# Starting the expert stage of a ViT block from early counts, inside the attention block

## The diff under test

- The expert pipeline is part of the attention's block. Its steps 0 to 5 stand at the ends of the attention's steps 41 to 46, behind their own work on VectorE, ScalarE and TensorE; the rest follows without a meeting of the engines.
- At the attention's step 25 an early plan counts the full slots that the first 25 triples' rows fill, and makes a table of 16 of them. These are the first 16 slots. The other 76 come from a second table, which is made from the final counts in expert steps 6 to 10. Padding is written by SyncE behind the loads of the first 16 slots.
- The expert stage's tiles are cut from `hnT`, its PSUM banks are dealt out anew, and the rings grow: 16 slots of loaded rows for 8, 8 of output rows for 4. The peeled part is 28 steps for 8, the loop 4 rounds of 16 steps for 10 of 8.
- The last batches of triples are 3, 3, 3 for 3, 3, 2, 1. The attention's pipeline has 47 steps for 48.

```diff
-BATCH_SIZES = [2, 3, 5, 5, 5, 5, 5, 4, 3, 3, 2, 1]
+BATCH_SIZES = [2, 3, 5, 5, 5, 5, 5, 4, 3, 3, 3]
+EARLY_BATCH = 5
+EARLY_SLOTS = 16
-SLOT_UNROLL = 8
-RUN = SLOT_UNROLL + 2
-WORDS = SLOTS - RUN + 1
-OUT_RING = 4
+SLOT_UNROLL = 16
+LATER = SLOTS - EARLY_SLOTS
+RUN = 10
+WORDS = LATER - RUN + 1
+OUT_RING = 8
...
-        STEPS = TRIPLES + 5
+        STEPS = TRIPLES + 4
+        COUNT_AT = sum(BATCH_SIZES[:EARLY_BATCH + 1]) + 4
+        COLUMNS_AT, ROW_AT, TABLE_AT, SHARES_AT = COUNT_AT + 1, COUNT_AT + 2, COUNT_AT + 3, COUNT_AT + 6
+        EXPERTS_AT = TRIPLES - 2
...
-                plan.sync(sp)
+                load_rows = experts.loader(sp)
+                sp.wait_ge(plan.s_early, 1)
+                sp.wait_ge(s_xhi, experts.over)
+                sp.wait_ge(s_xlo, experts.over)
+                for b in range(EARLY_BATCH - 3, EARLY_BATCH + 1):
+                    sp.wait_ge(s_sc[b % 4], scattered(b))
+                for j in range(EARLY_SLOTS):
+                    load_rows(0, j)
+                plan.fill(sp)
+                for b in range(len(BATCHES) - 4, len(BATCHES)):
+                    sp.wait_ge(s_sc[b % 4], scattered(b))
+                experts.load_later(sp, load_rows)
...
-                for r in range(4):
-                    pool.wait_ge(s_sc[r], scattered(max(b for b in range(len(BATCHES)) if b % 4 == r)))
+                experts.gpsimd(pool)
...
-                plan.scalar(act)
+                    if n >= EXPERTS_AT:
+                        experts.peeled(experts_step, n - EXPERTS_AT)
+                experts.rest(act, experts_step, STEPS - EXPERTS_AT)
...
+                    if n == TABLE_AT:
+                        plan.early_table(dve)
...
-                dve.wait_ge(s_placed, len(BATCHES))
-                plan.vector(dve)
+                    if n == COUNT_AT:
+                        plan.early_count(dve, kept.run[(EARLY_BATCH + 1) % 2][0:SLOTS, :])
+                    if n == COLUMNS_AT:
+                        plan.early_columns(dve)
+                    if n == SHARES_AT:
+                        plan.early_shares(dve)
+                    if n >= EXPERTS_AT:
+                        experts.peeled(experts_step, n - EXPERTS_AT)
+                experts.rest(dve, experts_step, STEPS - EXPERTS_AT)
...
-                plan.tensor(pe)
+                    if n == ROW_AT:
+                        plan.early_row_of_columns(pe)
+                    if n >= EXPERTS_AT:
+                        experts.peeled(experts_step, n - EXPERTS_AT)
+                experts.rest(pe, experts_step, STEPS - EXPERTS_AT, load_words)
...
+class Experts:
+    LAST = 4
+    PEEL = 28
+    COUNT, JUMPS, COLUMNS, ROW, WORDS_AT = 6, 7, 8, 9, 10
...
+        self.over = -(-used // TRIPLE)
+        b = kept.banks
+        self.t_ps, self.up_ps, self.down_ps = b[0:2], [(b[2], b[3]), (b[4], b[6])], (b[5], b[7])
...
+    def peeled(self, step, n):
+        step(0, n, lambda lag: n >= lag)
+
+    def rest(self, eng, step, first, round_begins=lambda i: None):
+        for n in range(first, self.PEEL):
+            self.peeled(step, n)
+        loops = (SLOTS - self.PEEL) // SLOT_UNROLL
+        with eng.Fori(0, loops) as i:
+            round_begins(i)
+            for j in range(self.PEEL, self.PEEL + SLOT_UNROLL):
+                step(i, j, lambda lag: True)
+        for n in range(self.PEEL + SLOT_UNROLL * loops, SLOTS + self.LAST):
+            step(loops, n - SLOT_UNROLL * loops, lambda lag, n=n: n - lag < SLOTS)
...
+        def step(i, j, live):                       # VectorE
+            peeled = isinstance(i, int) and i == 0
+            if live(0):
+                normalise(i, j)
+            if live(1):
+                low(i, j - 1)
+            if peeled and j == self.COUNT:
+                plan.count(dve, last_run)
+            if peeled and j == self.JUMPS:
+                plan.jumps(dve)
+            if peeled and j == self.COLUMNS:
+                plan.later_columns(dve)
+            if live(3):
+                gelu_low(i, j - 3)
+            if peeled and j == self.ROW:
+                plan.later_table(dve)
+            if live(4):
+                finish(i, j - 4)
+            if peeled and j == self.WORDS_AT:
+                plan.words(dve)
...
+        def expert_of(i, j):                        # TensorE
+            if isinstance(i, int):
+                return self.expert(pe, SLOT_UNROLL * i + j)
+            half, k = divmod(j - self.PEEL + self.LAST, 8)
+            if half == 2 or half == 1 and k < 2:
+                half, k = half - 1, k + 8
+            return (words[half] >> 3 * k) & (EXPERTS - 1)
```

More of the change, by code:

```diff
@@ L727, in _, with attention @@
                         transposes(k - 3)
-def attention(nc, kept, hnT, ffn, plan, a):
+def attention(nc, kept, hnT, ffn, plan, experts, a):
     with ExitStack() as ctx:
@@ L1343, in _ @@
                             pe.wait_ge(s_rk_read, b + 1)
+                        if n == TABLE_AT:
+                            pe.wait_ge(plan.s_early, 1)
                         logits(n - 2)
@@ L1372, in __init__ @@
         f = sb("expert_rows", [SLOTS, 5, EXPERTS])
+        early = sb("early_slots", [SLOTS, EXPERTS + 1])
+        early_jump = sb("early_slot_jumps", [SLOTS, EXPERTS])
+        early_row = sb("early_rows_of_first", [SLOTS, 1])
         le = sb("expert_order", [SLOTS, EXPERTS, EXPERTS])
@@ L1386, in __init__ @@
[L1386 to L1413, removed]
@@ new lines, in __init__, with link, slots_of @@
+        s = c[:, C_ID0 + 1:C_ID0 + 2]
+        desc = c[:, C_DESC:C_DESC + EXPERTS]
+        sq = [SLOTS, EXPERTS, EXPERTS]
+        steps = 0
+        def link(dve, ins):
+            nonlocal steps
+            steps += 1
+            ins.then_inc(s_p, 1)
+            dve.wait_ge(s_p, steps)
+        def slots_of(dve, run, more):
+            link(dve, nc.vector.tensor_tensor(f[:, 0, :], run, c[:, C_RUN0:C_RUN0 + EXPERTS], ALU.subtract))
+            link(dve, nc.vector.tensor_scalar(f[:, 1, :], f[:, 0, :], float(more), None, ALU.add))
+            link(dve, nc.vector.tensor_copy(n_i[:, 0, :], f[:, 1, :]))
+            link(dve, nc.vector.tensor_scalar(n_i[:, 1, :], n_i[:, 0, :], int(np.log2(SLOT)), None, ALU.arith_shift_right))
+            link(dve, nc.vector.tensor_copy(f[:, 2, :], n_i[:, 1, :]))
@@ new lines, in row_of_columns, with early_row_of_columns, early_table @@
+        def row_of_columns(pe, ready, row, rows, done):
+            pe.wait_ge(ready, 1)
+            for n, col in enumerate((1, 4)):
+                last = nc.tensor.matmul(row[:, n * rows:(n + 1) * rows], sl[:, col:col + 1],
+                                        kept.const[0:SLOTS, C_ID:C_ID + rows], start=True, stop=True)
+            last.then_inc(done, 1)
+        def early_row_of_columns(pe):
+            row_of_columns(pe, s_early_col, early_ps, EARLY_SLOTS, s_early_row)
+        def early_table(dve):
+            dve.wait_ge(s_early_row, 1)
+            nc.vector.tensor_copy(table[:, 0:2, 0:EARLY_SLOTS], early_ps.rearrange("p (n s) -> p n s", n=2)).then_inc(s_early, 1)
@@ new lines, in count, with jumps @@
+        def count(dve, run):
+            nc.vector.tensor_copy(run_i[:, :], run[0:1, :]).then_inc(s_counted, 1)
+            slots_of(dve, run, SLOT - 1)
+        def jumps(dve):
+            link(dve, nc.vector.tensor_tensor(f[:, 2, :], f[:, 2, :], early[:, 0:EXPERTS], ALU.subtract))
+            link(dve, nc.vector.tensor_scalar(f[:, 1, :], f[:, 2, :], -float(SLOT), float(REGION), ALU.mult, ALU.add))
+            link(dve, nc.vector.scalar_tensor_tensor(out=f[:, 4, :], in0=early_jump[:, :], scalar=float(SLOT), in1=f[:, 1, :],
+                                                     op0=ALU.mult, op1=ALU.add))
@@ L1466, in vector @@
[L1466 to L1477 removed]
+                width = LATER + 1 - 2 * n
@@ new lines, in words, with fill @@
+            nc.vector.tensor_tensor(table[:, 2, 0:WORDS], wi[:, 0, :], wi[:, 2, :], ALU.bitwise_or).then_inc(s_words, 1)
+        def fill(sp):
+            rows = kept.by_expert
+            sp.wait_ge(s_pad, 2)
+            sp.dma_start(rows[DUMMY:DUMMY + SLOT, :].rearrange("(p k) c -> p k c", k=2), pad[:, :, :]).then_inc(s_fill, 16)
+            sp.wait_ge(s_counted, 1)
+            for x in range(EXPERTS):
+                at = sp.value_load(run_i[0:1, x:x + 1], min_val=0, max_val=DUMMY - SLOT)
+                sp.dma_start(rows[bass.ds(at, SLOT), :].rearrange("(p k) c -> p k c", k=2), pad[:, :, :]).then_inc(s_fill, 16)
+            sp.wait_ge(s_fill, 16 * (EXPERTS + 1))
@@ L1505, in steps @@
-        def steps(eng, step, round_begins=lambda i: None):
-            for n in range(PEEL):
-                step(0, n, lambda lag, n=n: n >= lag)
-            with eng.Fori(0, LOOPS) as i:
-                round_begins(i)
-                for j in range(PEEL, PEEL + SLOT_UNROLL):
-                    step(i, j, lambda lag: True)
-            for n in range(PEEL + SLOT_UNROLL * LOOPS, SLOTS + LAST):
```

(204 more changed lines are left out.)

352 lines of the change are left out of this document (96 added, 256 removed).

## The computation

```python
h = tok(x, gamma, beta, W, b)                       # (128, 169, 128)
n = layernorm(h)
q, k, v = sigmoid(n @ Wq), sigmoid(n @ Wv), sigmoid(n @ Wk)
h = h + softmax(masked(q @ k.T / sqrt(128))) @ v    # strictly causal, within an image
xt = layernorm(h).reshape(-1, 128)
probs = softmax(xt @ Ws + bs); e = argmax(probs)    # one expert of 8 for each token
y = gelu(xt @ W1[e] + b1[e]) @ W2[e] + b2[e]        # 128 -> 512 -> 128
out = h + y * max(probs)
```

## The kernel as it stood

| what | value |
|---|---|
| three timed runs | 891.37, 891.39, 891.57 us (median 891.39) |
| the profiled execution's own time, and its span | 891.76 us, 889.9 us |
| TensorE matmul busy, of the span | 788.2 us (89%) |
| VectorE, ScalarE, GpSimd busy | 679.3, 628.5, 552.5 us |
| mean granted TensorE clock | 0.953 |

### One profiled run, no edit

The page is one execution under the profiler, slowest core; times in us unless marked ns, Lnnn a source line. Parts: engine busy times, 40 slices in busy tenths (PEclk is TensorE's granted clock), DMA queues, the critical chain, the costliest instruction groups (busy, mean ns, idle before and its releaser), DMA issues. The chain is left out here.

```text
span 889.9 us, 26612 instructions
## 1 busy us (share of the span) xinstructions
PE 788.2 (89%) x7918; PEld 720.6 (81%) x7931; DVE 679.3 (76%) x2565; ACT 628.5 (71%) x1382; POOL 552.5 (62%) x660
## 2 busy tenths in 40 slices
PE   3789999998699999999999996089999999999993
PEld 2779999997488888888889885069999999999973
DVE  5889999999578576675666678268888888888872
ACT  1868999998655556665655552068888888998882
POOL 3749999998103517447455676526666666666654
PEclk9899999999699999999999998589999999999997
DMA  8979889892214223333322221222333323233320
GB/s 349 415 294 347 301 323 326 284 333 110 92 39 139 64 66 110 103 92 89 89 79 69 80 84 47 96 68 82 86 84 87 85 75 87 81 89 86 88 64 4
DMA packets 71642, 121.98 MB, mean 137 GB/s; under 512 B 11890, under 2 KB 59467, under 8 KB 68744
## 3 DMA queue, kind: packets, MB, share of 16 engines
q1 hardware_dynamic: 58568, 97.55, 33.1%
q0 software_dynamic: 12416, 22.87, 7.9%
q10 hardware_dynamic: 576, 0.54, 0.2%
HBM read 85.86 MB, written 36.12 MB: 137 GB/s over the span
## 5 line engine op out<-in xcount | busy, mean ns | idle before, releaser
L913 POOL DMA_INDIRECT rows_by_expert<-attn_payload,attn_row_index x171 | 170.4, 997 | 174.9 <-DVE attn_row_index L1188 125.5
L1551 POOL DMA_INDIRECT out<-ffn_out_rows,ffn_rows x184 | 193.8, 1053 | 115.3 <-DVE ffn_x_n L1612 79.5
L1580 ACT ACTIVATE ffn_gelu<-bank,b_sb 128x256 f32<-128x256 f32 x368 | 144.0, 482 | 2.6 <-PE bank L1681 2.6
L688 PE MATMUL bank<-tok_scaled_weights,tok_x_row 128*128 128x128 f32 x1192 | 140.7, 275 | 0.8 <-ACT tok_scaled_weights L358 0.3
L688 PEld LDWEIGHTS bank<-tok_scaled_weights,tok_x_row 128*128 128x128 f32 x1192 | 138.7, 192 | 2.1 <-DVE tok_scaled_weights L602 1.1
L1697 PE MATMUL bank<-w_hi,ffn_gelu_hi 128*128 x736 | 131.0, 219 | 0.0
L1699 PE MATMUL bank<-w_hi,ffn_gelu_lo 128*128 x736 | 130.2, 219 | 0.0
L1629 DVE TENSOR_TENSOR ffn_gelu_lo<-ffn_gelu,ffn_gelu_hi 128x1024 f16<-128x1024 f32 x92 | 112.8, 1226 | 22.8 <-ACT ffn_gelu_hi L1591 20.7
L1698 PE MATMUL bank<-w_lo,ffn_gelu_hi 128*128 x736 | 130.1, 219 | 0.1
L446 POOL TENSOR_SCALAR tok_scaled_weights<-tok_w,tok_gamma 128x128 f32<-128x128 f32 x169 | 115.0, 693 | 13.4 <-PE bank L673 9.5
L358 ACT ACTIVATE tok_scaled_weights<-tok_w,tok_gamma 128x128 f32<-128x128 f32 x358 | 113.7, 397 | 2.9 <-PE bank L688 2.8
(11 more groups left out here) (214 smaller groups left out, 2028.0 us busy)
## 6 DMA issues: line engine op xcount, KB each, us to landing
tok_x_row<-x_tiles SPq DMA_DIRECT2D x11, 3328.0 KB, 12.3
ffn_rows<-rows_by_expert SPq DMA_DIRECT2D x92, 132.0 KB, 2.2
h_rows<-tok_h_row SPq DMA_DIRECT2D x13, 832.0 KB, 12.5
hnT<-x_img SPq DMA_DIRECT2D x7, 1352.0 KB, 17.1
attn_h_in<-h_rows SPq DMA_DIRECT2D x42, 192.0 KB
attn_w_ffn_f<-w SPq DMA_DIRECT2D x8, 512.0 KB, 3.8
tok_x_row<-x_tiles SPq DMA_DIRECT2D x2, 1536.0 KB, 31.3
out<-ffn_out_rows,ffn_rows POOLq DMA_INDIRECT x184
```

Of the source, the lines that this page charges most:

```text
L688: last = nc.tensor.matmul(o, tile(t, k), wg[:, t % 4, k, :], start=False, stop=k == TILES_IN - 1 and i == n - 1)
L913: nc.gpsimd.indirect_dma_start(out=kept.by_expert[:, :], out_offset=bass.IndirectOffsetOnAxis(ap=idx[0:rows, b % 4, TILES * j + k:TILES * ...
L1551: nc.gpsimd.indirect_dma_start(out=out[:, :], out_offset=bass.IndirectOffsetOnAxis(ap=pay[:, j % SLOT_UNROLL, k, D + 3:D + 4].bitcast(I32) ...
L1580: last = nc.scalar.activation(g[:, j % 2, c, :], up_ps[j % 2][c // 2][:, c % 2 * SLOT:(c % 2 + 1) * SLOT], ACT.Gelu, bias=kept.b1[:, bass. ...
```

## Timing with the edit

Run time went down by 1.1%.

| | before | changed |
|---|---|---|
| median of the timed runs | 891.38 us (889.85 to 891.57) | 881.01 us (878.93 to 882.20) |
| ratio | | 0.9885, 95% interval 0.9863 to 0.9907 |
| profiled execution, and its span | 891.76, 889.9 us | 882.20, 880.1 us |
| first expert product starts | 582.56 us | 551.51 us |
| slot 0 is finished (VectorE's last operation on it starts) | 591.35 us | 568.89 us |

The account below looks back on a forecast made before the run. TensorE was taken to wait for the scatters' chain in the gap and to be the bound beyond it. Gains of 41 us less 20 us given back made 21 us net: 870 us predicted, between 861 and 880 us.

Parts of the forecast that it names:

- the gap closes almost wholly: Between TensorE's last attention product and first expert product: early slots fill the wait, gaining 37 us almost wholly.
- 4 us for the clock: At the opening of the expert stage: about 4 us more gained because TensorE no longer restarts from half clock.
- the price of 16 more slots outside the loop: Expert slots outside the loop take 3.6 us each; 16 more of them cost some 9 us.
- 6 us for shared steps: At the attention's end: four shared steps, held by VectorE's small operations, cost some 6 us over their slots' price.
- 5 for the rest: Function table changes between Exp and Gelu, VectorE's second plan and the early plan at step 25 cost about 5 us.
- The new plan, padding and loads: During the early slots: second table, padding and late loads have the time of 16 slots, about 50 us of TensorE's work.
- GpSimd: Stores cannot start before about 574 us, but eight output slots wait and two stores are shorter than a slot.
- The strongest way to the other side: Shared steps leave TensorE's clock at half through 16 slots, 6.2 us each, losing 50 us, near 920 us; slower: 0.03.

## Afterwards

### Why the prediction was wrong

The direction and the mechanism held: with the expert stage started from an early table, TensorE no longer waits for the scatters, the plan, the padding and the first loads. The time missed was 11 us, in two terms of the sum: the step "the gap closes almost wholly" with its 4 us for the clock, and the price of 16 more slots outside the loop.

- **The gap closes.** The forecast was that 37 us of TensorE's wait, from its last attention product to its first expert product, are gained almost wholly, and 4 more from the clock. The first expert product came 31.1 us earlier (551.51 instead of 582.56), but slot 0 was finished only 22.5 us earlier (568.89 instead of 591.35): its way took 17.4 us instead of 8.8. After its own deductions of 6 us for shared steps and 5 for the rest the forecast left 30 us for the opening; 22.5 were measured. This is the larger miss, 7.5 us. A part of the 37 us was never a wait for the scatters but the attention's own last chain, whose products stand ahead of the expert products in TensorE's program. In the changed kernel with no shared step the last attention product ends at 547.9 us, the products that rank the last tokens for their experts start at 555.1 behind a wait of 3.4 us for VectorE, and the first expert product starts at 559.4, still 11.6 us behind the last attention product. That this chain makes the miss is read from the timeline; no run took it away. The attention's last product also came 2.9 us later than before (547.56 instead of 544.69).
- **The clock's 4 us.** That step failed outright. The forecast put 4 us on TensorE no longer restarting from half clock. The granted clock was 0.53 from 550 to 555 us and 0.58 on average from 560 to 570, while TensorE was busy for 2.5 to 4.1 of each 5 us from 545 to 565, between the attention's last small chains. The changed kernel doesn't escape the half clock; it meets it earlier. With no shared step it meets it too (0.50 from 555 to 560 us).
- **The shared steps.** Four steps shared with the attention's end were priced at 6 us over their slots; there are six. With the same early table and no shared step the kernel took 882.15 us against 881.01, and slot 0 was finished at 568.95 us against 568.89: the turns are worth nothing measurable. Each engine runs both chains in the one order of its program. ScalarE's copy of the last transposed rows stands behind the first slot's Gelu and a function table load, so that TensorE has the last logits at 556.5 us, where without sharing it has them at 550.6, and the last row indices are written at 570.4 us instead of 556.9. The timeline of ScalarE in the changed kernel shows three loads of a function table where the kernel without sharing has one:

```profile
553.11 1.28 ACT L1692 ACT_TABLE_LOAD   x1 [0.98 <-PE bank L1810]
554.41 1.57 ACT L1692 ACTIVATE hnT<-bank,b_sb 128x256 f32<-128x256 f32 x4
555.85 0.61 ACT L981 ACTIVATE attn_h_transposed<-bank 128x512 f32<-128x512 f32 x1
...
561.00 1.28 ACT L986 ACT_TABLE_LOAD   x1
...
565.29 1.28 ACT L1692 ACT_TABLE_LOAD   x1
```

- **The slots outside the loop.** Mechanism right, size off. The forecast took 3.6 us a slot from a window of 12 us in the kernel before (128 products in 12 us, at 39 a slot, are 3.66); the window's last 3.7 us already lay in the loop, where a slot takes 3.0. From one finish to the next it is 3.80 us, against 3.12 for the loop with its return shared out. Priced at 9 us, it measured 12.0 between slot 0 and slot 91 of the two kernels. Sixteen more straight-line slots alone, in the kernel before, made it 9.9 us slower (901.09 against 891.23); the other 2.1 us no run divides. The cause of the slow pace is TensorE's read of the expert number: with one read instead of two for each such slot, and the loop at its old place in the code, slot 0 to slot 91 took 284.9 us instead of 297.5, and the kernel 874.70 us instead of 881.01 although it carried 6.8 us of idle waits. With no read by TensorE outside the loop the pace there was 2.99 us, that of the loop.
- **The new plan, padding and loads.** They were said to fit under the 16 early slots, and that held: from 570 us on no engine waits for a load of rows, and from slot 4 to slot 10, around the making of the second table, a slot takes 3.5 to 4.3 us, at most 0.5 over the pace of 3.8. The early plan was said to stand at the attention's step 25; it counts the rows of the first 25 triples, but its steps are 29 to 35 (`COUNT_AT` is 25 + 4). What it costs alone no run shows.
- **GpSimd.** It was said to be free of the path. Its scatters ended 13 us later than before, at 586 us instead of 573, and still no slot waited for a store. Eight output slots stood ready for that.
- **The strongest way to the other side,** 16 slots at half clock and 920 us, didn't come: from 570 us the clock was full.

The main cause of the measured 10.4 us is therefore this sum: 22.5 us gained at the opening by the early table (all of it there without any shared step), less 12.0 us on the way from slot 0 to slot 91, mostly for 16 more slots in which TensorE reads the expert number twice from the table. The range was too narrow at its slow end: both missed terms had been taken from stretches of the kernel before that were partly something else (the attention's last chain in the gap, the loop in the window), and both erred the same way.

Not settled is how the 7.5 us of the opening divide between the attention's last chain, the half clock, the three function table loads (3.8 us of ScalarE) and the order of ScalarE's work. No run took one of them away alone.

### What to carry to other kernels

Measure the pace of a peeled or unrolled part from finish to finish of single units, not as a count over a window that may reach into the loop; here 3.6 stood for 3.8, and a longer peel cost more than the forecast gave it. In straight-line code read a register value once and keep it for both uses. After any edit ahead of a loop, look at the time of the loop's returns and at the packets of the instruction queue: here a saving of 15.8 us ahead of the loop was lost again at three returns (17.1 us), because 72 instructions fewer had moved the loop. When work is started early in turn with another stage's tail, run the same start without the turns as well: if the first unit is finished at the same time, the early data made the gain and the turns only delay the other chain.

### What the runs showed of the hardware

- A register read from the table, on TensorE between two products, costs 0.67 us of the pace (3.80 with two reads for each slot, 3.13 with one), and the last one, with the address arithmetic that goes with it, 0.14 (2.99 with none). Why the two differ so no run shows. The Trainium skill, page "DMA: Bandwidth & Descriptors", section "Latency and other measured facts", gives about 600 ns as the floor of a `tensor_load`; the 0.67 us between two reads and one agrees, and so do the waits of up to 0.6 us ahead of the second read's product.
- Where a loop lies in TensorE's code decides what a return to its head costs. The same 16-step loop returned in 4.8 to 5.0 us from finish to finish with 53 instruction packets in all, and in 9.9 to 11.4 us with 80 or 81, when only the instructions ahead of it changed in number. Three slow returns cost 17 to 18 us more than three short ones. The Trainium skill, page "Runtime: NRT & Kernel Launch", section "Instruction fetch mechanics", says that instructions come in blocks of 16 KiB into a small store and that a taken branch to a block not held there waits for its fetch. The traces agree: packets of 16.4 KB (0.87 MB in 53), nine more for each long return, and TensorE idle for 5.5 us on "issue". The section puts 256 instructions in a block and speaks of a window of two blocks for a branch; there the measurement differs. In 48 us, one round of the loop, the changed kernel runs 610 products and 608 weight loads, more than four such blocks, and from 740 to 850 us it goes round without one packet.
- Semaphore waits that are already satisfied aren't free on TensorE: 144 of them moved its next product by 6.8 us and 368 by 18.3 us, 0.05 us each.
